# Gated expert layer: experts chosen and gates made one step earlier, and the logits' exponentials ahead of the query copy

**Profiler page.** How to read it: one execution, slowest core, us unless ns; L and a number is a source line. 1 busy time by engine, 2 the same in 40 slices (tenths; PEclk the granted TensorE clock), 3 DMA queues, 4 the chain that set the end, 5 groups by cost and what they waited for, 6 DMA issues and landing times.

```text
span 818.2 us, 17776 instructions
## 1 busy us (share of the span) xinstructions
PE 758.5 (93%) x6320; PEld 617.3 (75%) x6320; DVE 523.1 (64%) x2338; ACT 397.4 (49%) x739; POOL 103.8 (13%) x166
## 2 busy tenths in 40 slices
PE   4888999999999999999999989798998999999997
PEld 3455887878787787877888866566666688897987
DVE  6686756665667755656565577787778866654232
ACT  1444444453445677676776633323242454544543
POOL 7495132120000000000100001010000101000000
PEclk9779999999999999999999987999798999999999
DMA  6627201000001310000000001000000000000000
GB/s 162 180 65 190 80 26 53 1 2 1 1 7 52 98 54 2 1 1 2 1 2 2 1 14 52 14 1 2 0 2 1 1 2 1 7 2 8 2 8 7
DMA packets 22294, 22.70 MB, mean 28 GB/s; under 512 B 3248, under 2 KB 16064, under 8 KB 22208
## 3 DMA queue, kind: packets, MB, share of 16 engines
q1 hardware_dynamic: 22208, 21.57, 9.5%
HBM read 21.04 MB, written 0.52 MB: 26 GB/s over the span
## 4 chain that ended last, share of the span: by engine, by line
PE 83%; DVE 10%; issue 3%; ACT 3%; DMA 0%; SPq 0%; ACTq 0%; DVEq 0%
PE ybank L550 25%; PE hbank L550 23%; PE smax L550 13%; PE sexp L550 12%; PE cbank L550 8%; DVE smax L1092 2%; DVE qm_stack L1112 2%; PE cbank L685 1%; DVE acc L1247 1%; ACT probs L905 1%; DVE q_lo L1033 1%; DVE row_max L1092 1%; PE cbank L692 0%; PE smax L569 0%; PE hbank L569 0%
## 5 line engine op out<-in xcount | busy, mean ns | idle before, releaser
L905 ACT ACTIVATE probs<-sexp 128x1024 f32<-128x1024 f32 x96 | 98.3, 1024 | 129.8 <-PE sexp L550 129.8
L943 ACT ACTIVATE hidden<-hbank,hid_bias 128x256 f32<-128x256 f32 x256 | 100.3, 475 | 77.1 <-PE hbank L550 76.9
L550 PE MATMUL ybank<-down_a,hidden 128*128 128x128 f32 x1024 | 129.4, 279 | 1.6 <-DVE acc L1247 1.6
L550 PEld LDWEIGHTS ybank<-down_a,hidden 128*128 128x128 f32 x1024 | 119.2, 192 | 8.1 <-issue 2.3
L1092 DVE CUSTOM_DVE_ANT_0 smax<-smax,mask 128x256 f32<-128x256 f32 x224 | 88.2, 455 | 53.2 <-PE smax L550 47.8
L550 PE MATMUL hbank<-normed_hi,up_hi 128*128 128x256 f32 x384 | 116.4, 303 | 1.4 <-ACT hidden L943 1.3
L550 PE MATMUL hbank<-normed_lo,up_hi 128*128 128x256 f32 x384 | 108.0, 281 | 0.0
L550 PE MATMUL hbank<-normed_hi,up_lo 128*128 128x256 f32 x384 | 107.9, 281 | 0.0
L1247 DVE SCALAR_TENSOR_TENSOR acc<-ybank,gate_use,acc 128x128 f32<-128x128 f32 x224 | 68.0, 345 | 50.6 <-PE ybank L550 50.2
L550 PE MATMUL smax<-k_stack,q_stack 32*128 32x256 f32 x480 | 62.8, 336 | 22.2 <-DVE qm_stack L1112 17.7
L550 PEld LDWEIGHTS hbank<-normed_hi,up_hi 128*128 128x128 f32 x384 | 72.6, 189 | 9.7 <-issue 7.0
(11 more groups left out here) (204 smaller groups left out, 1319.9 us busy)
## 6 DMA issues: line engine op xcount, KB each, us to landing
up_in<-in_up_w SPq DMA_DIRECT2D x24, 256.0 KB, 2.7
pre_act<-in_mask SPq DMA_DIRECT2D x16, 256.0 KB, 2.9
glu_w<-in_glu_w SPq DMA_DIRECT2D x3, 512.0 KB, 4.9
x<-in_x SPq DMA_DIRECT2D x4, 128.0 KB, 4.2
ctx_t<-in_ctx_t SPq DMA_DIRECT2D x4, 128.0 KB, 4.1
out<-x SPq DMA_DIRECT2D x4, 128.0 KB, 1.8
wk<-in_wk SPq DMA_DIRECT2D x4, 64.0 KB, 2.8
wv<-in_wv SPq DMA_DIRECT2D x4, 64.0 KB, 2.6
```

The lines of the kernel that those rows point to most:

```text
L550: return nc.tensor.matmul(o, lhs, rhs, **kw)
L905: last = act.activation(probs[:, k % PROBS, :, :, :].rearrange("p j t n -> p (j t n)"), sexp[:, :, :].rearrange("p j n -> p (j n)"), ACT.Exp)
L943: last = act.activation(hidden[:, done % 2, 2 * u + c, :], hbank[:, u, c * S:(c + 1) * S], func, bias=hid_bias[layer][:, e, 2 * u + c:2 * ...
```

**Starting point.**

| | before |
|---|---|
| median of 3 runs | 823.04 us (822.61 to 827.25) |
| profiled execution: its time, and span on the core | 819.93 us, 818.2 us |
| TensorE busy | 758.5 us (93%) |
| VectorE busy | 523.1 us (64%) |
| ScalarE busy | 397.4 us (49%) |
| mean granted TensorE clock | 0.958 |
| slot 10 (473.70 to 522.70 us), clock | 49.00 us, 0.83 |
| slot 11 (522.70 to 563.90 us), clock | 41.20 us, 0.96 |
| slot 12 (563.90 to 610.60 us), clock | 46.70 us, 0.89 |
| slot 13 (610.60 to 656.50 us), clock | 45.90 us, 0.93 |
| slot 14 without its end (656.50 to 700.00 us), clock | 43.50 us, 1.00 |

**Task.**

```python
x = x + tanh(g_xattn[0]) * xattn0(layernorm(x), ctx, mask1)
x = x + tanh(g_ffn[0])   * moe0(layernorm(x))          # relu, 8 experts, top 2
x = x + tanh(g_xattn[1]) * xattn1(layernorm(x), ctx, mask0)
x = x + tanh(g_ffn[1])   * moe1(layernorm(x))          # gelu, 8 experts, top 2
x = x + tanh(g_xattn[2]) * xattn2(layernorm(x), ctx)   # scores within 4 positions
x = x + tanh(g_ffn[2])   * moe2(layernorm(x))          # gated: below
x = x + tanh(g_xattn[3]) * xattn3(layernorm(x), ctx)   # distance decay on the scores
x = x + tanh(g_ffn[3])   * moe3(layernorm(x))          # relu, 8 experts, top 1
# xattn: 16 heads of 8, softmax over 256 context positions; x is 4 x 256 x 128

def moe2(x):                                           # the gated layer
    scores = softmax(x @ router_w)                     # 8 experts
    _, sel = top_k(scores + expert_bias, 2)
    top = take_along_axis(scores, sel)
    # every chosen expert e:  (silu(x @ w1[e]) * (x @ w3[e])) @ w2[e]
    # and a shared expert for every token
    return swiglu(x, sw1, sw2, sw3) + sum_k(top[k] * swiglu(x, w1[sel[k]], w2[sel[k]], w3[sel[k]]))
```

**Modification.** In the gated slots VectorE's program runs `choose_experts` and `make_gates` at the start of the slot, ahead of the first `glu_hidden`, instead of in step 1 after `split_max`. The first `add_max` of such a slot, which stood between the two, goes to the general place of `add_max`, behind `add_expert`. So that the exponentials are there, ScalarE's program takes `exp_logits` ahead of `copy_q_stack` in the last step of slots 9 to 12. In the other slots the order stays: `choose_experts` before the first step, `make_gates` in step 0. No operation is added or left out.

```diff
--- before.py
+++ after.py
@@ -994,9 +994,12 @@
                             exponentials(a, s - 2)
                         if (slot, s) in splits:
                             high_up(splits[slot, s])
+                        gated_next = prev is not None and prev // LANES == 2
+                        if gated_next and s == STEPS + 1:
+                            exp_logits(prev)
                         if nxt is not None and s == STEPS + 1:
                             copy_q_stack(nxt)
-                        if prev is not None and s == STEPS + 1:
+                        if prev is not None and s == STEPS + 1 and not gated_next:
                             exp_logits(prev)
 
 
@@ -1294,10 +1297,11 @@
                 for slot in range(PHASES + LAG):
                     a, f, nxt, prev = phases(slot)
                     fl = f // LANES if f is not None else None
+                    if f is not None:
+                        choose_experts(f)
                     if fl == 2:
+                        make_gates(f)
                         glu_hidden(f, 0)
-                    if f is not None and fl != 2:
-                        choose_experts(f)
                     for s in range(SLOT_STEPS):
                         if fl == 2 and 1 <= s < experts(2):
                             glu_hidden(f, s)
@@ -1310,10 +1314,6 @@
                         if a is not None and f is None and s % 2 == 0 and 2 <= s <= STEPS:
                             add_max(a, s // 2 - 1)
                         if f is not None and fl != 2 and s == 0:
-                            make_gates(f)
-                        if fl == 2 and s == 1:
-                            choose_experts(f)
-                            add_max(a, 0)
                             make_gates(f)
                         if nxt is not None and s == STEPS:
                             low_part(nxt, "k", k_hi, k_lo, smax[:, 1, 0:S])
@@ -1328,7 +1328,7 @@
                             low_up(splits[slot - 1, SLOT_STEPS - 1])
                         if nxt is not None and s == STEPS:
                             low_part(nxt, "q", q_hi, q_lo, smax[:, 0, S:2 * S])
-                        if fl is not None and a is not None and s < STEPS and s % 2 and (fl, s) != (2, 1):
+                        if fl is not None and a is not None and s < STEPS and s % 2:
                             add_max(a, s // 2)
                         if prev is not None and s == STEPS + 1:
                             turned_low_part(prev)
```

**After the run.** The edit saved 3.2% of the run time.

| | before | after |
|---|---|---|
| median of 6 runs each | 825.39 us (822.61 to 827.57) | 799.07 us (796.2 to 799.5) |
| ratio, 95% interval | | 0.9675 (0.9645 to 0.9704) |
| profiled execution: time, span | 819.93 us, 818.2 us | 796.2 us, 794.5 us |
| mean granted clock | 0.958 | 0.981 |
| slots 10 to 13 together | 182.7 us | 160.9 us |

A forecast was written before the change was run, and what follows sets the result against it. TensorE was taken to bound the kernel outside the gated slots, VectorE at each gated slot's start. From 823.0 us, 4 us of direct gain and 15 us of clock gave 804 us, range 798 to 817.

The forecast's parts named there:

- VectorE bounds the start of a gated slot: Gated slot's start: VectorE runs choice, gates, query addition, first accumulation; TensorE waits 1.63 and 1.00 us, working 0.94 of 3.30.
- ScalarE has room for the exponential: On ScalarE, ahead of the query copy: the exponential finds 0.83 us idle, so the copy is not delayed.
- Up to 1 us of new waiting at the slot's start: At the first gated product: VectorE's first product starts 0.3 to 1.5 us later, so TensorE waits up to 1 us.
- feared other side: Early in the slot: late first product starves TensorE, clock drops there and stays low longer; about 827 us, slower given 0.03.
- Direct gain of 1 us a slot, 4 us in all: Gated slots: second down projection at about 482.9 instead of 483.77, 1.5 us earlier in others; called 1 us a slot.
- 15 us from the clock: Behind the stall in all four gated slots: most clock drops vanish once it is broken up, saving 15 of 18 us.
- Two like slots, 49.00 us at a clock of 0.83 and 41.20 us at 0.96: Two gated slots taken as alike: 13.4 us more at half speed cost 7.8 us, about half a microsecond each.
- A stretch busy 2.41 us out of 4.00 keeps the clock: TensorE busy 2.41 of 4.00 us keeps full clock; hence waits of at most 1 us between matmuls should avoid most drops.

**Why the prediction was right, and where its steps missed.**

The main cause of the 26 us is TensorE's clock. Before, the start of each of the four gated slots left TensorE almost idle for some 3 us (in the first of them busy 0.94 us of 3.30), and each time the clock went from 2.4 to 1.2 GHz behind it, for 36.5 us in all. With the old order kept and only those waits filled with matmuls that nothing reads, the clock was 1.00 in all four slots, they took 167.8 us instead of 182.7, and the kernel took 808.61 us where the kernel before took 822.91. With the new order and a wait of 2.95 us put back, the clock fell again in all four slots of the profiled execution, which was the slowest; ten runs took 814.33 to 830.87 us.

Step by step:

- **VectorE bounds the start of a gated slot: right.** The wait for the query addition went from 1.63 to 0.61 us in the first gated slot, and the wait of 1.00 us for the first accumulation went away.
- **ScalarE has room for the exponential: right.** It ran at 472.05 us, and the query copy behind it waited 0.15 us for TensorE, not for ScalarE. With the exponentials behind the copy again the four slots took 164.2 us instead of 160.9. This part is needed, though small.
- **Up to 1 us of new waiting at the slot's start: right as a bound, too high as a price.** It was 0.69 us in the first gated slot. The other three show no such wait. The feared other side, that the clock would fall there instead, did not happen.
- **Direct gain of 1 us a slot, 4 us in all: too small.** The second down projection came 1.3, 2.0, 2.0 and 2.2 us earlier after the start of its slot, 7.5 us in all (in the first slot 8.69 us after it, not 10.00). Forecast were 0.9 us and three times 1.5 us, which is 5.4, and the sum then rounded them down to 4. What had been allowed for at the slot's start did not come in three of the four slots.
- **15 us from the clock: near, with both of its terms too large.** The forecast priced a microsecond at half speed at half a microsecond, 18 us for all of it, and took off 3 for what would stay. All 36.5 us gone were worth 14.9 us in the kernel with filled waits, so a microsecond cost 0.41. In the changed kernel 3.3 us at half speed are left, in the first gated slot. They cost some 0.6 us: there its chain is 1.3 us shorter, but the slot only 0.7 us shorter than with filled waits. The gain was thus about 14.3 us. The Trainium skill, in "TensorE: Matmul & The Clock Gate", section "HAM oscillation — how this bites in real kernels", puts the penalty at half of the throttled time; by that estimate 36.5 us would cost 18 us. The trace shows less here, 14.9.
- **Two like slots, 49.00 us at a clock of 0.83 and 41.20 us at 0.96: not alike.** The price of half a microsecond was read from their difference of 7.8 us. With the waits filled both had the full clock, and still took 42.4 and 39.6 us. Only some 5 of the 7.8 us were the clock's; over the 13.4 us more at half speed that makes under 0.4. One part of why the price is under a half can be seen: at full speed TensorE waits longer for VectorE. In the first gated slot two later waits for the query addition grew from 0.61 and 0.72 us to 1.05 and 1.04 us. The rest is not explained.
- **A stretch busy 2.41 us out of 4.00 keeps the clock: it did once, and once not.** The kernel before kept it in such a stretch (510 to 514 us). The changed one, at the same place of its first gated slot, with 2.41 us of 4.00 between 502 and 506 us, lost it for about 3.3 us, as these windows of it show (the granted clock is the third number from the end):

```profile
502.00:506.00 4.00, 2.41 (x14) 1.77 (x13) 3.90 (x16) 1.56 (x4) 0.00 (x0) 0.87 0.23 76
506.00:510.00 4.00, 3.42 (x20) 2.87 (x19) 2.02 (x7) 1.58 (x5) 0.00 (x0) 0.71 0.08 29
```

In sum, the shorter chain gave about 7.5 us of the 21.8 us of the four slots, and the clock the other 14.3 us. The forecast had 4 and 15. That 15 came near 14.3 is luck: it is the difference of two terms, 18 and 3 us, which were 3.1 and 2.4 us too large. The sum of 19 us fell short of the four slots by 2.8 us and of the medians by 7.3. Of the 26.3 us between the medians 4.5 lie outside the four slots or in the spread of the runs (5 us for the six of the kernel before). In the profiled executions 1.6 us of them stand behind the last gated slot, where the clock of the kernel before is 0.66 between 750 and 755 us and the changed kernel keeps 1.00. What brought that fall was not tried.

**What to carry to other kernels.**

Look at the granted clock right behind every stretch in which TensorE mostly waits. Here a stall of 3 us with 2.6 us of waits cost 1.5 to 6.2 us more behind it (each gated slot against the same slot with its stall filled). One experiment tells what is to be had: fill the stall with matmuls that nobody reads, and time that. Two stretches that differ in their clock give its price only if they are alike in all else. Short chains of tiny operations on another engine (here 2.6 us of links on 128x16 tiles) belong where TensorE has a queue of independent work, even if a first product is held up by some tenths.

**What was not expected of the hardware.**

- Waits of about 1 us can be enough. In the kernel with the choice alone moved, the clock fell behind waits of 0.61 and 1.14 us with 0.5 us of matmuls between, and stayed at its lower level for over 10 us in the second gated slot (mean 0.50 from 530.8 to 545.0 us). In the next slot of the same execution, behind waits of 0.61 and 1.00 us, it held.
- The length of the stretch at half speed varies widely behind like stalls: in the kernel before about 17, 3, 10 and 6 us in the four gated slots, 10 to 13 (from clocks of 0.83, 0.96, 0.89 and 0.93). Ten runs of the kernel with the stall put back spread over 16.5 us, while the four runs with the stall filled spread over 1.2 us and the six of the changed kernel over 3.3 us. What decides the length was not tried.
